# Head attention: one subtraction of the row maxima on GpSimd and one exponential on ScalarE, in place of eight biased exponentials

## The diff under test

GpSimd gets a new instruction for each batch: it adds the negated maxima, broadcast along the 128 columns of each head, to the scores of all eight heads in place. ScalarE then takes one exponential of 128 x 1024 without a bias, where it took eight of 128 x 128 with a bias each. A new semaphore, `sub_done`, stands between the two. On GpSimd the subtraction of batch t + 2 stands ahead of the routing hook of step t; ScalarE's place for the exponentials is as it was.

```diff
+        sub_done = sem("sub_done")
...
             @block.gpsimd
...
+                def subtract(n):
+                    pool.wait_ge(max_done, n + 1)
+                    pool.tensor_tensor(sc[n % 2][:], sc[n % 2][:], mx[n % 2][:].unsqueeze(2).to_broadcast([P, HEADS, P]), ALU.add)\
+                        .then_inc(sub_done, 1)
+
+                subtract(0)
+                subtract(1)
                 for t in range(hooks_end):
+                    if t + 2 < batches:
+                        subtract(t + 2)
                     route.pool_at(pool, t)
                 route.wait_all(pool)
 
             @block.scalar
             def _(act):
                 def exponentials(n):
-                    act.wait_ge(max_done, n + 1)
-                    for h in range(HEADS):
-                        last = act.activation(sc[n % 2][:, h, :], sc[n % 2][:, h, :], ACT.Exp, bias=mx[n % 2][:, h:h + 1])
-                    last.then_inc(exp_done, 1)
+                    act.wait_ge(sub_done, n + 1)
+                    act.activation(sc[n % 2][:], sc[n % 2][:], ACT.Exp).then_inc(exp_done, 1)
```

## What the kernel has to compute

```python
def _L1_gnn_ref(X, A, D, W_q, b_q, W_k, b_k, W_v, b_v, W_o, b_o, dist_scale):
    Q = (X @ W_q + b_q).reshape(b, n, H, D_K).transpose(0, 2, 1, 3)   # H = 8, D_K = 16
    ...
    scores = jnp.einsum('bhqd,bhkd->bhqk', Q, K) / jnp.sqrt(jnp.float32(D_K))
    scores = scores - dist_scale * D[:, None, :, :]
    scores = jnp.where(A[:, None, :, :] <= 0, jnp.float32(-1000000000.0), scores)
    attn = jax.nn.softmax(scores, axis=-1)
    out = jnp.einsum('bhqk,bhkd->bhqd', attn, V)
    return out.transpose(0, 2, 1, 3).reshape(b, n, H * D_K) @ W_o + b_o
...
x = x + _L1_gnn_ref(_layernorm(x, axis=-1), adj, adj, ...)
x = x + _L1_ffn_ref(_layernorm(x, axis=-1), ...)
```

## The kernel as it stood

| | us |
|---|---|
| time, median of 3 runs (lowest to highest) | 4130.47 (4125.57 to 4132.18) |
| the profiled execution's own time | 4125.51 |
| its span in the trace | 4123.6 |

### Profiler output for the unedited kernel

The page is one execution under the profiler, slowest core; times in us unless marked ns, Lnnn a source line. Parts: engine busy times, 40 slices in busy tenths (PEclk is TensorE's granted clock), DMA queues, the critical chain, the costliest instruction groups (busy, mean ns, idle before and its releaser), DMA issues. The chain is left out here.

```text
span 4123.6 us, 49902 instructions
## 1 busy us (share of the span) xinstructions
PE 3121.9 (76%) x14500; PEld 2383.7 (58%) x14500; DVE 2527.2 (61%) x7152; ACT 1712.7 (42%) x3200; POOL 1201.9 (29%) x1153
## 2 busy tenths in 40 slices
PE   4755664888884996757888888888888866648997
PEld 4643442665663784545666666666666643336885
DVE  5864443767763785856445555554555557757888
ACT  3642332656763784112222222222222224427886
POOL 0562443012223574002112211121122112450772
PEclk7656886878986997768888888888888877768998
DMA  4213442321100774210000000000000004113774
GB/s 126 73 45 110 127 129 68 98 90 38 35 20 26 239 245 149 77 59 1 1 0 0 0 0 0 0 0 0 0 0 0 0 21 143 44 40 97 244 247 142
DMA packets 215614, 281.94 MB, mean 68 GB/s; under 512 B 64301, under 2 KB 143555, under 8 KB 215388
## 3 DMA queue, kind: packets, MB, share of 16 engines
q1 hardware_dynamic: 188124, 223.18, 18.1%
q0 software_dynamic: 27264, 56.28, 3.9%
HBM read 195.77 MB, written 83.58 MB: 68 GB/s over the span
## 5 line engine op out<-in xcount | busy, mean ns | idle before, releaser
L1087 POOL DMA_INDIRECT rows_y<-e_yrow,e_dest x468 | 517.1, 1105 | 466.7 <-DVE e_yrow L1238 351.7
L512 POOL DMA_INDIRECT rows_x<-e_rows,e_idx_a x192 | 189.5, 987 | 863.9 <-DVEq L503 812.1
L1128 ACT ACTIVATE e_g_full<-e_hid,e_bias_t 128x512 f32<-128x512 f32 x390 | 268.8, 689 | 264.5 <-PE e_hid L1303 253.2
L1226 DVE TENSOR_TENSOR e_g_lo<-e_g_full,e_g_hi 128x512 fp32r<-128x512 f32 x454 | 293.6, 686 | 6.1 <-ACT e_g_hi L1133 1.9
L1301 PE MATMUL e_hid<-e_x_hi,e_w1t 128*128 128x512 f32 x390 | 183.7, 471 | 110.8 <-issue 83.1
L1133 ACT ACTIVATE e_g_hi<-e_g_full 128x512 fp32r<-128x512 f32 x340 | 214.9, 632 | 34.0 <-PE e_ysum L1303 12.1
L2488 POOL TENSOR_TENSOR sl_sw<-sl_sw,sl_mx 128x512 f32<-128x512 f32 x72 | 72.9, 1045 | 508.6 <-DVE sl_mx L2544 508.6
L512 POOL DMA_INDIRECT rows_x<-e_rows,e_idx_b x192 | 190.7, 993 | 58.5 <-issue 57.6
L2808 PE MATMUL sl_bank<-sl_st,sl_in_t 128*128 128x256 f32 x768 | 172.3, 381 | 0.0
L1477 ACT ACTIVATE ha_sc<-ha_sc,ha_mx 128x128 f32<-128x128 f32 x512 | 156.4, 393 | 27.9 <-DVE ha_mx L1587 27.7
L1302 PE MATMUL e_hid<-e_x_lo,e_w1t 128*128 128x512 f32 x390 | 162.8, 417 | 0.0
(11 more groups left out here) (548 smaller groups left out, 8195.1 us busy)
## 6 DMA issues: line engine op xcount, KB each, us to landing
e_w1t<-e_scr SPq DMA_DIRECT2D x78, 512.0 KB, 5.2
e_w2t<-e_scr SPq DMA_DIRECT2D x78, 512.0 KB, 3.6
e_xrow<-rows_x SPq DMA_DIRECT2D x117, 260.0 KB, 4.0
e_scr<-e_cut SPq DMA_DIRECT2D x32, 512.0 KB, 3.0
e_w1t<-e_scr SPq DMA_DIRECT2D x39, 256.0 KB, 3.0
e_w2t<-e_scr SPq DMA_DIRECT2D x39, 256.0 KB
ha_fetched<-rows_y SPq DMA_DIRECT2D x16, 512.0 KB, 4.0
mm_fetched<-rows_y SPq DMA_DIRECT2D x16, 512.0 KB
```

Of the source, the lines that this page charges most:

```text
L512: pool.indirect_dma_start(c.rows_x[:], bass.IndirectOffsetOnAxis(ap=idx[:, n:n + 1], axis=0), self.xn[:, r % RROWS * GB + b, :], None, bou ...
L1087: pool.indirect_dma_start(rows_y[:], bass.IndirectOffsetOnAxis(ap=dest[:, j % DRING, k:k + 1], axis=0), yrow[j % 2][:, k, :], None, bounds ...
L1128: act.activation(g_full[k][:], hid[k][:], ACT.Gelu, bias=biases(i)[:, j:j + 1]).then_inc(gelu_done, 1)
L1226: dve.tensor_tensor(g_lo[k][:], g_full[k][:], g_hi[k][:].bitcast(F32), ALU.subtract).then_inc(lo_done[k], 1)
```

## Forecast, written ahead of the run

No engine is full in head attention; the DVE-ACT-PE-ACT chain per batch and each engine's program order bound it. 4130 + 60 lost behind bursts - 10 gained = 4180 us; predicted 4181, range 4145 to 4215.

## Measured

The edit cost 2.8% of the run time.

The changed kernel takes 4250.86 us (median of 4 runs, 4242.19 to 4256.54) against 4128.02 us of the kernel before on the same chip: a ratio of 1.0283, with a 95% interval of 1.0265 to 1.0301, or 122.8 us longer. The forecast was slower, at 4181 us with a range to 4215 us; the loss is more than twice that forecast.

A forecast was written before the change was run, and what follows sets the result against it.

The forecast's parts named there:

- the sign: Whole kernel: slower by over 0.2%, chance 0.88; within 0.2%, 0.05; faster by over 0.2%, 0.07.
- The mechanism and the delay of the first batch behind a burst: Head attention: a subtraction behind POOL's burst of 16 scatters (20.4 us) makes that batch's exponentials end 14.5 us late.
- The batches behind it win back some 4 us of that, so 10 us a burst: Head attention after each burst: following batches have their maxima ready and recover some 4 us, leaving 10 us lost.
- the largest term: POOL's order in head attention: six scatter bursts with subtractions behind them, 10 us each, 60 us lost.
- ScalarE's shorter work, net of the hand-off, gains 10 us: Head attention: one exponential (about 1.02 us) replaces eight (2.44), POOL's subtraction adds about 2.1; net 10 us gained over 64 batches.
- PE's clock after the stop is a small matter: PE in head attention after a burst's stop: the drop of its clock was taken as small, with no size given.

## Looking back

### Why the forecast had the sign right and the size wrong

The main cause of the 122.8 us is the order of GpSimd's work: six times the subtraction of a batch stands behind a burst of 16 indirect scatters, which takes 20.4 us, and the whole stage stops for it. With the scatters spread, two behind each subtraction, and nothing else altered, the kernel was only 24.4 us slower than the one before: 98.4 of the 122.8 us are the burst's. The other way round, with the subtraction replaced by a write of one element per partition behind the same bursts, and the eight exponentials as before, it was 88.2 us slower. Each of these differences is taken against the kernel before on the same chip.

1. *The mechanism and the delay of the first batch behind a burst: right.* The forecast had the exponentials 14.5 us late; the trace of the changed kernel shows 14.34 us at the second burst (23.40 us from the burst's start to their end, against 9.06), and 11.6 to 14.4 us at the six bursts, on top of what was late already at the batch ahead. One row was misread without harm to the sum: the 0.42 us within which PE was said to take the exponentials is PE's idle time ahead of them; PE began 0.05 us after their end, at 960.40 against 960.35.

2. *The batches behind it win back some 4 us of that, so 10 us a burst: wrong.* This step mis-sized the largest term: 60 us were forecast, and 98.4 us went when the burst was spread, 16.4 us a burst. The trace of the changed kernel says the same by itself. Take as a batch's delay the start of its reciprocal on DVE against the kernel before, each counted from the first batch. It jumps at the six bursts by 12.8, 16.3, 14.0, 16.7, 14.0 and 11.9 us, 85.7 in all; ahead of each next burst it is larger than behind the one before, and at the last batch it is 117.7. The time between the starts of the second and the third burst shows it, by the timeline of GpSimd: in the kernel before from 951.29 us to

```profile
1022.15 0.97 POOL L512 DMA_INDIRECT rows_x<-e_rows,e_idx_a  x1 [50.49 <-DVEq L503]
```

   and in the kernel after, from 977.24 to

```profile
1065.08 0.99 POOL L512 DMA_INDIRECT rows_x<-e_rows,e_idx_a  x1 [9.69 <-DVEq L503]
```

   that is 70.86 us before and 87.84 after, 17.0 us longer for the same eight batches. Only one more batch had its maxima ready when the burst ended, since scores have two buffers. DVE works in order: it stood 16.57 us at the reciprocal of the delayed batch, and the maxima of later batches lie behind that. ACT had stood 15.74 us and PE 14.76 us, each waiting for the one before it. Where every engine stops at the same place, none has work done ahead by which to win time back. In the run with a write of one element in the subtraction's place, where neither a subtraction nor a shorter exponential plays a part, the delay rose by 10.8 to 16.4 us at each of the six bursts, and 86.1 us of it were still there at the last batch.

3. *ScalarE's shorter work, net of the hand-off, gains 10 us: wrong in sign.* The gain itself was there: with one exponential a batch on a maximum common to the eight heads, and nothing on GpSimd, the kernel was 23.3 us faster by the medians, and its last batch 14.9 us earlier by the traces. But with the burst spread, the subtraction and the single exponential together were 24.4 us slower. The forecast priced only ACT's wait for GpSimd, by the 1.045 us of a subtraction of half the size. It put nothing for DVE, and some of DVE's instructions stand still while the subtraction runs. A subtraction of the same size on tiles that no other engine uses, with the scatters spread and ACT's work as before, made the kernel 34.9 us slower, though no other engine waited for GpSimd. In this run the normalisation, the penalty and one addition of the routing, right behind the maxima in DVE's order, took 82.7 us where they had taken 29.1; an addition of 128 x 64 went from 0.23 to 1.93 us and ended within 0.1 us of the subtraction. The Trainium skill, page "SBUF — State Buffer", section "Who interferes with whom", says that a VectorE instruction with two SBUF inputs contends with a GpSimd instruction that reads SBUF, and that whoever issues second fully blocks. This trace agrees: the addition has two inputs in SBUF, starts 0.04 us behind the subtraction and ends 0.08 us behind its end. How much of the 34.9 us is the spreading of the scatters, which no run took alone, stays open.

4. *PE's clock after the stop is a small matter: borne out by the rows, isolated by no run.* At the second burst the eight turns took 1.97 us, at a granted clock of 0.50 (1.2 GHz), where they had taken 1.09 at 1.00. But the kernel before was often no better at these batches. Here are its turns at the third burst, and then those of the kernel after:

```profile
1031.26 1.97 PE L1683 MATMUL ha_turned_w<-identity,ha_sc 128*128 128x128 f32 x8 [1.70 <-ACT ha_sc L1477]
```

```profile
1088.53 1.97 PE L1691 MATMUL ha_turned_w<-identity,ha_sc 128*128 128x128 f32 x8 [15.99 <-ACT ha_sc L1486]
```

   At the six batches behind a burst they took 1.39, 1.09, 1.97, 1.10, 1.97 and 1.97 us before, and 1.97 each after, 2.3 us more in all. From the end of the exponentials to PE's product with v the six batches needed 32.4 us before and 36.7 after. So some 4 us of the 122.8 are PE's and ACT's slower way behind the stop, an estimate from the timelines of the two kernels. A run with 88 more turns in the wait was no faster (4254.57 us), but there the clock had fallen again before the exponentials came, so it says nothing of the clock's price.

The pieces measured one by one, 88.2 for the order, 34.9 for DVE's stops with the scatters spread and -23.3 for the shorter exponential, sum to 99.8 us; 23 of the 122.8 us are in none of them. By the delays of the last batch in the traces the pieces are 86.1, 35.4 and -14.9, 106.6 together of 117.7, so 11 us are in none. ACT's wait for GpSimd in every batch is the main candidate: with the scatters spread ACT stood 127.0 us for the subtraction, where it had stood 27.7 us for the maxima. No run took it alone.

### What to carry to other kernels

Before work that each batch waits for is given to an idle engine, look for the longest stretch of other work in that engine's order; if the wait is one stage of a chain that stops every engine, count the whole delay each time, and take a win-back only from work that the buffers let someone do ahead. Then look at what the neighbours do while the new instruction runs: here DVE's instructions right behind the maxima stood still for up to 1.7 us in a subtraction that they had nothing to do with. What pays is ScalarE's shorter work, if GpSimd is left out of it: one exponential with one maximum common to the eight heads as its bias made the kernel 23 us faster by the medians, 15 us by the traces.

### What the runs showed of the hardware that had not been expected

- GpSimd's subtraction and some of DVE's instructions exclude each other. With a subtraction that nobody waits for, the penalty's second instruction went from 0.75 to 2.27 us on the mean, the normalisation from 0.35 to 0.68 us. It works the other way too: where DVE's first penalty instruction was running (0.42 us from 924.69), the subtraction took 2.00 us from 924.86 instead of 1.89; at all 15 such places of the run with the subtraction that nobody waits for it took 2.00 or 2.01.
- A bare semaphore signal in GpSimd's program freed ACT 12 us before the scatters ahead of it were done (970.33 against 982.45 us); a write of 0.1 us in its place came only after them.
- PE's granted clock was 1.00 while it made 88 turns in 9.8 us, and when PE had stood 6.3 us without work behind them it was at 0.50 again, 1.2 GHz.
